# Rank-one biases as three-row and two-row products, and probabilities times values once per node tile for four heads

**Profile.** One profiled execution on the slowest core, in us unless ns is written; L12 is line 12 of the kernel. 1 busy time (PEld: TensorE's weight loads), 2 busy tenths in 40 slices (PEclk: granted clock), 3 DMA queues, 4 the chain that ended last, 5 costly groups with the idle time before them and its releaser, 6 DMA issues.

```text
span 373.5 us, 4996 instructions; the slowest of 8 cores (370.3 to 373.5 us)
## 1 busy us (share of the span) xinstructions
PE 336.7 (90%) x1663; PEld 240.8 (64%) x1663; DVE 223.0 (60%) x750; ACT 190.1 (51%) x413; POOL 86.9 (23%) x128
## 2 busy tenths in 40 slices
PE   3679999999699997999988999789998999999982
PEld 3656666666335555775466879656766776888851
DVE  3677878745588568221153364790256558798756
ACT  3256676573686535332444455454222148988740
POOL 2475676521000002000000010020011151045542
PEclk9999999999999999899799999999999889999998
DMA  8997000000000000000000000000000008500001
GB/s 210 321 311 276 3 0 4 0 0 0 0 2 1 0 0 3 0 0 0 2 0 0 2 1 2 0 1 2 0 1 0 2 7 206 125 3 2 3 1 56
DMA packets 4681, 14.43 MB, mean 39 GB/s; under 512 B 816, under 2 KB 1456, under 8 KB 4272
## 3 DMA queue, kind: packets, MB, share of 16 engines
q1 hardware_dynamic: 4656, 14.12, 13.1%
HBM read 10.45 MB, written 0.52 MB: 29 GB/s over the span
## 4 chain that ended last, share of the span: by engine, by line
PE 78%; DVE 12%; ACT 4%; DMA 2%; issue 2%; POOL 2%; SPq 0%; DVEq 0%; ACTq 0%; POOLq 0%
PE PS L402 9%; PE PS L1334 8%; PE PS L1277 7%; PE PS L1260 7%; PE PS L338 6%; PE PS L339 6%; PE PS L340 6%; PE PS L354 5%; PE PS L1488 4%; PE PS L1347 3%; DVE ST L294 3%; PE PS L346 2%; DMA X<-in_x 2%; PE PS L349 2%; PE PS L1462 2%
## 5 line engine op out<-in xcount | busy, mean ns | idle before, releaser
L402 PE MATMUL PS<-powers 128*128 128x512 f32 x208 | 65.5, 441 | 9.3 <-DVE powers L458 3.3
L402 PEld LDWEIGHTS PS<-powers 128*128 128x128 f32 x208 | 37.8, 190 | 27.9 <-issue 10.0
L308 POOL TENSOR_TENSOR RSTD<-VE,MHALF 128x4 f32<-128x4 f32 (+2 forms) x26 | 28.5, 1095 | 115.3 <-DVE NMEAN L303 115.3
L338 PE MATMUL PS<-mats,hnL 128*128 128x512 f32 x88 | 41.3, 469 | 4.0 <-POOL hnL L732 2.3
L607 ACT ACTIVATE GA<-PS,GB 128x128 f32<-128x128 f32 (+3 forms) x72 | 27.4, 425 | 31.4 <-PE PS L1347 16.7
L339 PE MATMUL PS<-mats,hnH 128*128 128x512 f32 x88 | 35.1, 399 | 0.0
L340 PE MATMUL PS<-mats,hnH 128*128 128x512 f32 x88 | 35.0, 398 | 0.0
L327 ACT ACTIVATE hn<-XR,NBIAS,RSTD 128x128 f32<-128x128 f32 x56 | 23.0, 485 | 21.4 <-POOL NBIAS L317 21.4
L917 DVE BATCH_NORM_STATS2 bst<-H 128x6 f32<-128x512 f32 x32 | 20.6, 685 | 19.4 <-ACT H L563 19.4
L458 DVE CAST powers<-PS 128x512 fp32r<-128x512 f32 x26 | 17.9, 687 | 22.1 <-PE PS L402 22.0
L1260 PE MATMUL PS<-aggS,W 128*128 128x512 f32 x64 | 30.0, 593 | 0.0
(11 more groups left out here) (229 smaller groups left out, 647.9 us busy)
## 6 DMA issues: line engine op xcount, KB each, us to landing
XR<-in_x SPq DMA_DIRECT2D x7, 512.0 KB, 16.4
W<-in_blocks SPq DMA_DIRECT2D x1, 3008.0 KB, 30.2
powers<-qk SPq DMA_DIRECT2D x12, 128.0 KB, 2.4
mats<-qk SPq DMA_DIRECT2D x12, 128.0 KB, 2.5
adjT<-in_adjT SPq DMA_DIRECT2D x1, 1024.0 KB, 5.2
adjN<-in_adjN SPq DMA_DIRECT2D x1, 1024.0 KB, 14.0
ROW<-in_rows SPq DMA_DIRECT2D x1, 704.0 KB, 20.8
X<-in_x SPq DMA_DIRECT2D x1, 512.0 KB, 8.0
```

Of the source, the lines that this page charges most:

```text
L308: g.tensor_tensor(ln_of(RSTD, j), ln_of(VE, j), MHALF[:, 0:LN_TILES[j]], ALU.pow).then_inc(ln_rstd, 1)
L338: t.matmul(ps, low[:, m, :], matH[:, m, :], start=start and m == 0, stop=False)
L402: last = t.matmul(bank(EIG[n % 2]), eig_src(s)[:, m, r * P:(r + 1) * P], eig_src(s)[:, m, :], start=m == 0, stop=m == NT - 1)
```

**Old kernel.**

| what | value |
|---|---|
| time, median of 3 runs | 377.86 us (376.05 to 407.72) |
| the profiled execution's own time | 375.29 us |
| its span on the slowest core | 373.5 us |
| TensorE busy | 336.7 us (90%) |
| VectorE busy | 223.0 us (60%) |
| ScalarE busy | 190.1 us (51%) |
| chain that ended last: TensorE, VectorE, ScalarE | 78%, 12%, 4% |
| products of probabilities and values (line 1488) | 256 records, 17.1 us busy |
| one-row bias products (lines 349 and 1308) | 36 records, 10.6 us busy |

**Reference program.**

```python
# layer 1, before its recurrent part
h = relu(einsum('ts,bsh->bth', adj, x @ Wg0 + bg0))
h = relu(einsum('ts,bsh->bth', adj, h @ Wg1 + bg1))
...
# layer 3
xp = einsum('mn,bnf->bmf', L_norm, x)
h = xp @ Wc + bc
x1 = relu(layernorm(h, g1, be1)) + x
q, k, v = heads(x1 @ Wq), heads(x1 @ Wk), heads(x1 @ Wv)   # 4 heads of 32
attn = softmax(where(adjacency > 0, q k^T / sqrt(32), -1e9))
o = (attn @ v) @ Wo + bo
```

**Modification.** Three biases are cut into a high part in float32r and the rest. The row sums get three rows, and the bias rows hold matching parts, so that one float32r product of three contracted rows carries the outer product; for `L3_bc` the left side is ones and two rows are enough. VectorE makes these rows in the second pass over layer 0. The bias products are issued ahead of the wait for the main product's input, and the main products then run without a bias between them. `PT` gets four buffers in place of two, and probabilities times values are issued once per node tile for four heads (16 products) in place of once per turn for two (8 products). `trace_rows` shares the storage of `Dg`.

```diff
+RANK1 = 3
+RANK1_ROWS = ROWS[:3]
+PT_TURNS = 4
...
-        def to_node_major(ps, feat, weights, bias=None, left=None):
+        def to_node_major(ps, feat, weights, biased=False):
             for i in range(NT):
-                last = t.matmul(ps[:, i, :], feat[:, i * P:(i + 1) * P], weights, start=True, stop=bias is None)
-                if bias is not None:
-                    by = ones[0:1, :] if left is None else left[0:1, i * P:(i + 1) * P]
-                    last = t.matmul(ps[:, i, :], by, one_row(bias), start=False, stop=True)
+                last = t.matmul(ps[:, i, :], feat[:, i * P:(i + 1) * P], weights, start=i == 0 and not biased, stop=i == NT - 1)
             return last
+        def bias_of(name, rows=RANK1):
+            return bias_rows[0:rows, RANK1_ROWS.index(name), :]
...
+                def rank1_factors(part):
+                    if part == 0:
+                        dve.wait_ge(rs_ok, 1)
+                        v.tensor_scalar(sign[:], ident[0:RANK1, 0:RANK1], -2.0, 1.0, ALU.mult, ALU.add)
+                        v.tensor_copy(one_rows[:], ones[0:2, :])
+                        v.tensor_copy(bias_high[:], ROW[0:RANK1, 0:len(RANK1_ROWS), :])
+                        step(v.tensor_copy(rs_high[:], rs_row[:]))
+                    if part == 1:
+                        v.tensor_scalar(bias_signed[:], bias_high[:].bitcast(F32), sign[:, 1:2], None, ALU.mult)
+                        step(v.tensor_scalar(rs_signed[:], rs_high[:].bitcast(F32), sign[:, 2:3], None, ALU.mult))
+                    if part == 2:
+                        v.scalar_tensor_tensor(flat(bias_rows[:]), flat(ROW[0:RANK1, 0:len(RANK1_ROWS), :]), ident[0:RANK1, 1:2], flat(bias_signed[:]),
+                                               ALU.mult, ALU.add)
+                        v.scalar_tensor_tensor(sum_rows[:], rs_row[:], ident[0:RANK1, 2:3], rs_signed[:], ALU.mult, ALU.add).then_inc(rank1_ok, 1)
...
                 def second_pass():
                         if i % 2 == 1:
                             mask(i // 2)
+                            rank1_factors(i // 2 - 4)
...
                 def layer1():
+                    pe.wait_ge(rank1_ok, 1)
                     for k in range(OWN):
+                        for i in range(NT):
+                            t.matmul(bank_tiles(3 * k + 2)[:, i, :], sum_rows[:, i * P:(i + 1) * P], bias_of("L1_bg0"), start=i == 0, stop=False)
                         pe.wait_ge(own_kept, k + 1)
-                        to_node_major(bank_tiles(3 * k + 2), aggS[:, k, :], w("L1_Wg0"), "L1_bg0", rs_row).then_inc(g_w0, 1)
+                        to_node_major(bank_tiles(3 * k + 2), aggS[:, k, :], w("L1_Wg0"), biased=True).then_inc(g_w0, 1)
...
-                        t.matmul(bank(3 * k + 1), one_row("L1_bg1"), rs_row[:], start=True, stop=False)
+                        t.matmul(bank(3 * k + 1), bias_of("L1_bg1"), sum_rows[:], start=True, stop=False)
...
                 def heads():
+                        t.matmul(bank_tiles(4 * k + 1), one_rows[:], bias_of("L3_bc", 2).unsqueeze(1).to_broadcast([2, NT, D]), start=True, stop=False)
                         pe.wait_ge(p_xpF, k + 1)
-                        to_node_major(bank_tiles(4 * k + 1), hF[:, k, :], w("L3_Wc"), "L3_bc").then_inc(p_wc, 1)
+                        to_node_major(bank_tiles(4 * k + 1), hF[:, k, :], w("L3_Wc"), biased=True).then_inc(p_wc, 1)
...
-                def weighted(q):
-                    k, tile = q // (2 * NT), q // 2
-                    probs_kept(pe, q + 1)
-                    if q % 2 == 0 and tile >= 2:
+                def weighted(tile):
+                    k = tile // NT
+                    probs_kept(pe, 2 * tile + 2)
+                    if tile >= 2:
                         pe.wait_ge(q_z, tile - 1)
                     for i in range(NT):
-                        for h in range(2):
-                            head = slice(HD * (2 * (q % 2) + h), HD * (2 * (q % 2) + h + 1))
-                            last = t.matmul(PS[head, 6 + tile % 2, 0:P], vT[:, k, i, head], PT[:, q % 2, h, i * P:(i + 1) * P], start=i == 0, stop=i == NT - 1)
+                        for h in range(HEADS):
+                            head = slice(HD * h, HD * (h + 1))
+                            last = t.matmul(PS[head, 6 + tile % 2, 0:P], vT[:, k, i, head], PT[:, (2 * tile + h // 2) % PT_TURNS, h % 2, i * P:(i + 1) * P],
+                                            start=i == 0, stop=i == NT - 1)
...
                         probs_T(q)
-                        if q:
-                            weighted(q - 1)
                         if q % 2 == 0 and q >= 2:
+                            weighted(q // 2 - 1)
                             sums_T(q // 2 - 1)
```

More of the change, by code:

```diff
@@ L133, in build @@
         tiny = sb("tiny", [P, 64])
-        rs_row = sb("rs_row", [1, NODES])
+        rs_row = sb("rs_row", [RANK1, NODES])
+        sign = sb("sign", [RANK1, RANK1])
+        bias_rows = sb("bias_rows", [RANK1, len(RANK1_ROWS), D], F32R)
+        one_rows = sb("one_rows", [2, P], F32R)
         c11 = sb("c11", [1, 4])
@@ L140, in build @@
         Dg = sb("Dg", [P, NT, P])
-        trace_rows = sb("trace_rows", [P, NT, P])
+        trace_rows = Dg
         dinvB = sb("dinvB", [P, NODES])
@@ L160, in build @@
             hr = sb("hr", [P, 2, 2, NODES], where=region)
+            rs_high = sb("rs_high", [RANK1, NODES], F32R, where=region)
+            rs_signed = sb("rs_signed", [RANK1, NODES], where=region)
+            sum_rows = sb("sum_rows", [RANK1, NODES], F32R, where=region)
+            bias_high = sb("bias_high", [RANK1, len(RANK1_ROWS), D], F32R, where=region)
+            bias_signed = sb("bias_signed", [RANK1, len(RANK1_ROWS), D], where=region)
         x1 = sb("x1", [P, OWN, NT, D])
@@ L184, in build @@
         RS = sb("RS", [P, TILES, HEADS])
-        PT = sb("PT", [P, 2, 2, NODES])
+        PT = sb("PT", [P, PT_TURNS, 2, NODES])
         RB = sb("RB", [P, 2, HEADS, HD])
@@ L230, in row @@
             return ROW[:, ROWS.index(name), :]
-        def one_row(name):
-            return ROW[0:1, ROWS.index(name), :]
         def row4(name):
@@ L263, in build @@
         adj_lo = sem("adj_lo")
-        mask_ok = sem("mask_ok")
+        mask_ok, rank1_ok = sem("mask_ok"), sem("rank1_ok")
         own_norm, own_hi, own_lo, own_agg, own_kept, rows_T, x_ok = (
@@ L551, in first_pass @@
                             act.wait_ge(setup_sums, 3)
-                            a.activation(rs_row[:], PS[0:1, 6, :], ACT.Copy).then_inc(rs_ok, 1)
+                            a.activation(rs_row[:], PS[0:RANK1, 6, :], ACT.Copy).then_inc(rs_ok, 1)
                     act.wait_ge(vec_in, 16)
@@ L693, in attention @@
                             sums_kept(q // 2 - 1)
-                        if q >= 2:
-                            act.wait_ge(at_pv, q - 1)
+                        if q >= PT_TURNS:
+                            act.wait_ge(at_pv, (q - PT_TURNS) // 2 + 1)
                         for h in range(1 if q in KEPT_BY_DVE else 2):
                             act.wait_ge(at_t, 2 * q + h + 1)
-                            a.activation(PT[:, q % 2, h, :], bank(4 + h), ACT.Copy).then_inc(at_pa, 1)
+                            a.activation(PT[:, q % PT_TURNS, h, :], bank(4 + h), ACT.Copy).then_inc(at_pa, 1)
                         if q + 2 < TURNS:
@@ L1164, in attention @@
                             dve.wait_ge(at_t, 2 * q + 2)
-                            if q >= 2:
-                                dve.wait_ge(at_pv, q - 1)
-                            v.tensor_copy(PT[:, q % 2, 1, :], bank(5)).then_inc(at_pd, 1)
+                            if q >= PT_TURNS:
+                                dve.wait_ge(at_pv, (q - PT_TURNS) // 2 + 1)
+                            v.tensor_copy(PT[:, q % PT_TURNS, 1, :], bank(5)).then_inc(at_pd, 1)
                         if q % 2 == 1:
@@ L1231, in setup @@
                     for m in range(NT):
-                        last = t.matmul(PS[0:1, 6, m * P:(m + 1) * P], rowsum[:, m:m + 1], ident, start=True, stop=True)
+                        last = t.matmul(PS[0:RANK1, 6, m * P:(m + 1) * P], rowsum[:, m:m + 1].to_broadcast([P, RANK1]), ident, start=True, stop=True)
                     last.then_inc(setup_sums, 1)
@@ L1289, in layer1 @@
                     pe.wait_ge(w_late, 16)
-                    pe.wait_ge(row_in, 16)
-                    pe.wait_ge(rs_ok, 1)
                     pe.wait_ge(yaff_ok, OWN)
@@ L1514, in attention @@
                     first_layer_T(0)
-                    weighted(TURNS - 1)
+                    weighted(TILES - 1)
                     sums_T(TILES - 1)
```

**After the run.** Faster: a run takes 2.7% less time than it did.

The changed kernel takes 366.74 us in the median of four runs (365.79 for the fastest). Its ratio to the kernel before is 0.9725, with a 95% interval of 0.9692 to 0.9758, so 2.4% to 3.1% faster. One of these four runs (404.50 us) and two of the four of the kernel before beside them were disturbed and stand in no ratio; without it the median of the changed kernel is 366.61 us. Eight later runs of the kernel before gave a median of 376.97 us, seven more 375.92 us. The profiled execution took 366.87 us with a span of 365.1 us, 8.4 us shorter in both than the profiled one before.

A forecast was written before the change was run, and what follows sets the result against it. TensorE was taken to bound the kernel almost everywhere the change acts. Heads 4, layer 1's biases 3.5 and 1.2, attention 1.5 and VectorE's new work 0 sum to about 10 us from 377.9: 368.0 us, range 363.5 to 373.0.

The forecast's parts named there:

- Attention: Products with the values overlap four ways, not two; at most 0.5 us a tile over about seven tiles, less longer bursts: 1.5 us.
- The heads: Wc products without bias products between: a graph's four tiles go from 3.3 to about 0.9 us; 4 us counted.
- VectorE's new work: In the second pass, where VectorE has room, the new work was to cost 0.
- layer 1's second bias: From 1.05 us a graph to about 0.23; graph 0's partly hid in a wait, so 1.2 us gained.
- TensorE bounds these stretches: Almost everywhere the change acts, TensorE bounds the kernel; it is on the chain of waits for 78% of the span.
- alternating with bias products is dear: In the heads, one node tile costs 0.83 us with bias products around Wc's; four tiles without them take 0.89 us.
- the first bias: Layer 1: the alternation costs 2.4 us per graph, three-row products take a little back; 3.5 us gained in sum.
- The last tile's doubled product: In attention, part of the way to no gain: it adds 1 us at the end.
- The way to no gain: Four heads overlap no better, VectorE starves, the last tile costs more, the heads wait for VectorE: 375 us; within 2% 0.31.

**Why the prediction was right in the sum and wrong in three terms.**

The forecast was 368.0 us, from a median of 377.9 (a fall of 2.6%); 366.74 us was measured, and the ratio says 2.75%. The main cause of the gain is the change of the biases: with them changed and attention left as before, the kernel took 369.04 us, 7.9 us less than the 376.97 of the kernel before. Attention adds the other 2.3 us. Both halves of the bias change count. With the new three-row and two-row products put back between the main ones the kernel took 369.28 us, 2.5 us more than the changed one. With one-row float32 products grouped in their stead, and VectorE's work for the rows left out, it took 372.75 us, 6.0 us more.

That the sum came out is in part luck, for three terms missed and made up for one another. The heads (the start of layer 3, up to the last projection) gave 2.5 us and not 4, and VectorE's new work cost 1.2 us and not 0. Against that, layer 1's second bias, forecast at 1.2 us, was worth about 4 us, most of which, as far as the traces show it, is TensorE's clock; the prediction had no term for the clock anywhere.

**That TensorE bounds these stretches, and that alternating with bias products is dear: right, as to two thirds of the products' own time.** At full clock (granted 1.00), one graph's four node tiles in layer 1, main products and biases, took

| bias product | between the main products | grouped ahead |
|---|---|---|
| one row, float32 | 3.22 us (before) | 2.00 us |
| three rows, float32r | 2.58 us | 1.51 us (after) |

The place is worth 1.1 to 1.2 us, the kind of product 0.5 to 0.6 us, of 1.7 in all. In the whole kernel it is the other way round (2.5 us for the place, 6.0 for the kind): in the run with the one-row products the granted clock fell to 0.50 behind the second bias on four of eight cores. Between products of another row count a main product takes 0.42 us from start to start, among its own kind 0.23 us; grouping saves six changes of row count per group, about 0.19 us each. The Trainium skill, in TensorEngine Tiling (Array Packing), section Key Properties, says that changing the tiling mode drains TensorE. A cost of 0.19 us a change would fit that, but the page does not say that a product of one or three contracted rows is such a change, and no run here shows it.

**Layer 1, forecast 3.5 us for the first bias and 1.2 us for the second: right for the products' own time.** By the starts it is 2 x 1.71 = 3.4 us and 2 x 0.63 = 1.3 us (the three-row product of 512 columns took 0.42 us and not the estimated 0.23); on cores of like clock the stretch lost 4.5 us. What the sum lacked is the clock. A one-row second bias of 512 columns is followed by a granted clock of 0.50 on some cores: on 6 of the 24 cores in the three profiled executions that have it (one before the change, four with all biases grouped as one row, one with only this bias as one row), and on none of 40 in the five that have the three-row form. A core that falls there needs 2.9 us longer from the second pass to layer 2 than one with the same clock until then; that is so in all three executions. With this one bias put back as one row the kernel took 370.89 us against 366.74, about 4 us more (4.7 us by the ratios), of which 1.3 us is its own time. That the rest is the clock fits the 2.9 us, but in that run's only profile, its fastest execution, one core of eight fell, so the share of the clock is argued and not shown. Why only some cores fall is open.

**Heads, forecast 4 us: the mechanism held, the size did not.** Graph 0's transposes start 8.2 us after the first eigenvalue product (the products with `lamI`) instead of 13.0 (the profiled cores), a gain of 4.8 us. At the end of the stage 2.5 us of it were left in the median of the cores, 1.3 us on the profiled one. The step that failed was to count what graph 0 gains as the stage's gain, with everything behind it moving forward. TensorE now waits 1.43 us for graph 0's rows and 1.98 us for graph 1's, where it waited 0 and 0.51 us before, and in or after the second wait the granted clock falls to 0.50 for some microseconds on six of the eight cores, so that four projection records take 3.78 us instead of 1.94. Before the change the clock fell in this stage too, on all eight cores, but earlier: the keep-warm products (of ones and identity, which only keep TensorE busy) took 3.78 us then and 1.95 us after, so 1.8 of the 4.8 us is the clock. Eight more keep-warm products in the second wait brought the heads to 19.1 us on every core, against 22.9 before the change and 20.4 in the median after it: 3.8 of the 4 us, once the clock stays up. The whole kernel then took 365.79 us, 1 us less, with overlapping intervals.

**VectorE's new work in the second pass of layer 0, forecast 0: wrong, 1.2 us.** It was judged by the engine's busy share. But its last piece was put ahead of the rows for the trace sums, for which TensorE waits; there the chain runs through VectorE. Without this work the second pass was back at 35.2 us from 36.4.

**Attention, forecast 1.5 us: 2.0 us in the spans, 2.3 us in the times.** Four heads overlap twice as well as two (16 products in 1.01 us, against 8 in 1.00), but of the 1.0 us that TensorE saves in each steady tile only 0.2 us comes out (from 5.36 us a tile to 5.17). VectorE, busy for 4.9 of 5.2 us per node tile, is the likely limit, as forecast. The last tile's doubled product, held against the change as 1 us, cost nothing, as it takes no longer than half of it did.

The way to no gain that was named had four parts. Four heads did overlap better, VectorE was not starved and the last tile cost nothing; that the heads merely wait for other engines came true in part, with the two waits above.

**What to carry to other kernels.**

Small products that fix up a large one (biases, rank-one terms) should be issued in a run, ahead of the wait for the large one's input, and not in turn with it: in layer 1 the place was worth twice what the cheaper product was in TensorE's own time. In the kernel's time the cheaper product was worth more, so a sum of own times is not enough: look at the granted clock behind such products, on every core. When a stage of two items is shortened at the first item, follow the second item to the end of the stage, since the wait and the low clock move there. New work on an engine with room is free only behind the step that another engine waits for.

**What the runs showed of the hardware that was not expected.**

A one-row float32 product of 512 columns, twice within 4 us, was followed by half the clock on a quarter of the cores, though TensorE was busy all through; the three-row float32r form in its place never was, in 40 cores. Four one-row products of 128 columns in a run, in layer 1, had no such effect in the one execution that had them alone.

In the heads, main products of 128 rows and bias products in turn were followed by a granted clock of 0.50 for 6.8 us or more on all 16 cores of the two profiled executions that have them so (one-row float32 before the change, two-row float32r put back between), with no wait of TensorE in the 4.8 to 8.0 us from the eigenvalue products to the fall. With the two-row product ahead of the main ones none of 40 cores fell before the wait for graph 1's rows; with one-row products grouped ahead two of eight did.

VectorE's four operations on graph 1's rows took 2.61 us while GpSimd worked on tiles of 128x512 beside them, and 1.13 us before the change, when GpSimd was idle at that moment. That the one slows the other fits both traces, but no run took it apart.
